# Two tiles of a group in different parts of the array, in both expert stages, and an earlier first fetch

**Profile.** The page is one execution under the profiler, slowest core; times in us unless marked ns, Lnnn a source line. Parts: engine busy times, 40 slices in busy tenths (PEclk is TensorE's granted clock), DMA queues, the critical chain, the costliest instruction groups (busy, mean ns, idle before and its releaser), DMA issues.

```text
span 1198.6 us, 14906 instructions
## 1 busy us (share of the span) xinstructions
PE 1059.4 (88%) x4660; PEld 792.9 (66%) x4660; DVE 738.5 (62%) x1410; ACT 678.0 (57%) x2208; POOL 202.1 (17%) x312
## 2 busy tenths in 40 slices
PE   0225587999999999999999999999999999979998
PEld 0214466788888888888888888855554544446666
DVE  4666677678687677666868575266655663233344
ACT  6888888889898787777878676311111110012233
POOL 1000000000000000010101010133223321117774
PEclk9966779999999999999999999999999999989999
DMA  9999999999999898989999897688898888899920
GB/s 378 428 427 427 424 401 425 383 427 396 411 404 377 356 372 333 374 310 374 335 378 338 354 335 302 225 304 286 301 308 301 295 284 310 275 334 288 296 80 19
DMA packets 76944, 400.70 MB, mean 334 GB/s; under 512 B 10140, under 2 KB 32894, under 8 KB 60480
## 3 DMA queue, kind: packets, MB, share of 16 engines
q1 hardware_dynamic: 55920, 358.56, 78.6%
q0 software_dynamic: 11616, 32.13, 8.0%
q10 hardware_dynamic: 9328, 9.05, 2.6%
HBM read 376.55 MB, written 25.24 MB: 335 GB/s over the span
## 4 chain that ended last, share of the span: by engine, by line
PE 70%; DMA 15%; ACT 11%; DVE 2%; issue 2%; POOL 0%; SPq 0%; DVEq 0%; ACTq 0%
PE bank L915 38%; PE bank L930 22%; DMA raw<-in_adj 12%; ACT discard L595 10%; DMA prod<-sorted_rows 3%; PE bank L1029 1%; PE bank L961 1%; PE bank L1040 1%; PE bank L975 1%; PE bank L1071 1%; PE bank L1055 1%; PE bank L1020 1%; PE bank L969 1%; ACT root L582 0%; DVE prod L716 0%
## 5 line engine op out<-in xcount | busy, mean ns | idle before, releaser
L595 ACT ACTIVATE discard<-raw 128x512 bf16<-128x512 f32 x920 | 564.9, 616 | 56.5 <-DMA raw<-in_adj 55.5
L915 PE MATMUL bank<-turned,g 128*128 128x256 f32 x2120 | 489.3, 387 | 9.9 <-DVE turned L716 9.4
L915 PEld LDWEIGHTS bank<-turned,g 128*128 128x128 f32 x2120 | 409.3, 194 | 68.4 <-DVE turned L716 11.0
L716 DVE STREAM_TRANSPOSE turned<-raw 128x1024 f32<-128x1024 f32 x265 | 308.3, 1210 | 56.6 <-DMA raw<-in_adj 52.8
L930 PE MATMUL bank<-turned,g 128*128 128x512 f32 x608 | 284.4, 607 | 0.8 <-ACT prod L577 0.8
L930 PEld LDWEIGHTS bank<-turned,g 128*128 128x128 f32 x608 | 109.4, 192 | 107.5 <-issue 104.6
L595 ACT ACTIVATION_READ_ACCUMULATOR discard<-raw 128x1 f32 x920 | 172.7, 188 | 0.0
L478 POOL TENSOR_TENSOR pairs<-part 128x16 f32<-128x16 f32 x32 | 6.7, 208 | 670.8 <-ACT discard L595 670.8
L915 PE MATMUL bank<-prod,g 128*128 128x256 f32 x464 | 111.8, 384 | 2.9 <-DVE prod L716 2.9
L915 PEld LDWEIGHTS bank<-prod,g 128*128 128x128 f32 x464 | 88.5, 192 | 16.6 <-DVE prod L716 4.5
L551 POOL DMA_INDIRECT out<-raw,turned x88 | 88.1, 1001 | 62.1 <-DVE raw L856 37.4
(11 more groups left out here) (132 smaller groups left out, 691.9 us busy)
## 6 DMA issues: line engine op xcount, KB each, us to landing
raw<-in_adj SPq DMA_DIRECT2D x128, 2048.0 KB, 10.4
turned<-in_adj_t SPq DMA_DIRECT2D x152, 512.0 KB, 4.8
sorted_rows<-no_row POOLq DMA_DIRECT2D x22, 514.0 KB, 14.3
prod<-sorted_rows ACTq DMA_DIRECT2D x17, 514.0 KB, 5.5
xs<-in_x POOLq DMA_DIRECT2D x32, 256.0 KB, 6.8
raw<-in_pack SPq DMA_DIRECT2D x88, 80.5 KB, 3.2
prod<-sorted_rows SPq DMA_DIRECT2D x5, 514.0 KB, 8.6
out<-raw,turned POOLq DMA_INDIRECT x88, 3.7
```

Of the source, the lines that this page charges most:

```text
L595: nc.scalar.activation(discard[:, k % 2, :], raw[:, n % RAW, i, :], ACT.Copy, accum_out=part[:, s % 2, u, i, q:q + 1])\
L716: nc.vector.transpose(dst, src[:, :, :, p[2] % TQ, :]).then_inc(piece_turned, 1)
L915: ins = nc.tensor.matmul(bank[:, HROWS * u:HROWS * u + HROWS], g[:, t, b, :], slot(p)[:, b, :], start=(b == groups[0] and i in opens), sto ...
```

**Timings so far.**

| what | value |
|---|---|
| median of three runs | 1201.02 us |
| the profiled execution | 1200.28 us, span 1198.6 us |
| TensorE matmul (PE), busy | 1059.4 us, 88% |
| VectorE, ScalarE, GpSimd, busy | 62%, 57%, 17% |
| products of phase 2 (L930), 608 matmuls, 152 products | 284.4 us busy |
| first expert stage (L1029), 176 matmuls | 23.3 us busy |
| second expert stage (L1040), 176 matmuls | 25.4 us busy |
| chain that ended last | PE 70%, DMA 15%, ACT 11% |

**Task.**

```python
def gnn(H, A, W):
    r = A.sum(1) ** -0.5
    return relu((r[:, None] * A * r[None, :]) @ H @ W)

def ffn(x):                                  # 8192 rows of 128
    idx = argmax(x @ router_w.T + router_b, axis=-1)      # one expert a row
    h = relu(einsum('nd,ndh->nh', x, W1[idx]) + b1[idx])
    return relu(einsum('nh,nhd->nd', h, W2[idx]) + b2[idx])

x = x + gnn(layernorm(x), adj, W)
x = x + ffn(layernorm(x))
```

**Patch.** In the first stage tiles 2 and 3 of a group write partitions 64 to 95 of the bank instead of 0 to 31, and in the second stage they contract over partitions 64 to 96 and write a second bank; the order of issue is 0, 2, 1, 3. W2, b1 and b2 are laid out twice in DRAM, for either place, and a tile loads the layout that it needs. ScalarE issues the fetch of the first five tiles, where SyncE did, and asks for later tiles one step sooner; the first group comes three products sooner in the schedule. The declarations of banks are left out of the diff below (`two` is a pair of banks, `ro` its halves).

```diff
--- before.py
+++ after.py
@@ -145,7 +145,7 @@
         step(at + 7, "rank", n)
         step(at + (11 if n < NR - 1 else 10), "mark", n)
     PLACED = at + 10
-    FIRST_GROUP = PLACED + 11
+    FIRST_GROUP = PLACED + 8
     for n in range(NR, STRIPS - 2):
         at = max(ready[n], PLACED + 1)
         step(at, "message", n)
@@ -275,7 +275,7 @@
 
             return row[n % ROW_RING]
 
-        hid_r = [room(TG * P) for _ in range(2)]
+        hid_r = [room(TG // 2 * P) for _ in range(2)]
         RING = 7
         WEIGHTS = RING * TG
         weights = [room(PACKED + 3)[:, 0:PACKED] for _ in range(WEIGHTS)]
@@ -419,13 +425,8 @@
                     tile_expert[0:1, TG * k:TG * k + TG], engines=[mybir.EngineType.SP], min_val=0, max_val=E - 1)
                 for j, e in enumerate(experts_of):
                     sp.dma_start(weights[(TG * k + j) % WEIGHTS],
-                                 pack[bass.ds(e, 1)].rearrange("o p f -> (o p) f")).then_inc(weights_in[k % RING], 16)
-
-            def load_first_tiles():
-                for i in range(ROW_RING):
-                    sp.wait_ge(rows_sorted[i], 16 * B * len(range(i, NR, ROW_RING)))
-                for k in range(TILE_RING):
-                    sp.dma_start(tile[k], sorted_v[k]).then_inc(tile_in[k], 16)
+                                 pack[:, j // 2][bass.ds(e, 1)].rearrange("o p f -> (o p) f"))\
+                        .then_inc(weights_in[k % RING], 16)
 
 
             AHEAD = 6
@@ -435,8 +436,6 @@
                 loads_at.setdefault(min(at, end), []).append(k)
             for i, p in enumerate(phase2):
                 load_piece(p)
-                if i == FIRST_GROUP + AHEAD:
-                    load_first_tiles()
                 for k in loads_at.get(i, []):
                     load_weights(k)
             for n in range(NR, STRIPS):
@@ -635,6 +634,11 @@
                 nc.scalar.activation(hot_t[n % 2], pm[0:3 * E, :], ACT.Copy).then_inc(f_hot, 1)
 
             def group(k):
+                if k == 0:
+                    for i in range(ROW_RING):
+                        act.wait_ge(rows_sorted[i], 16 * B * len(range(i, NR, ROW_RING)))
+                    for i in range(TILE_RING):
+                        act.dma_start(tile[i], sorted_v[i]).then_inc(tile_in[i], 16)
                 if 0 <= k - 1 < GROUPS:
                     act.wait_ge(r_z, k)
                     if k == 1:
@@ -643,12 +647,13 @@
                         act.wait_ge(r_o, k - 2)
                     for j in range(TG):
                         w = weights[(TG * (k - 1) + j) % WEIGHTS]
-                        ins = nc.scalar.activation(hid_r[(k - 1) % 2][0:HID, P * j:P * j + P],
-                                                   rz[0:HID, P * j:P * j + P], ACT.Relu, bias=w[0:HID, HID + D:PACKED])
+                        at, c = P // 2 * (j // 2), P * (j % 2)
+                        ins = nc.scalar.activation(hid_r[(k - 1) % 2][at:at + HID, c:c + P], rz[at:at + HID, c:c + P],
+                                                   ACT.Relu, bias=w[at:at + HID, HID + D:PACKED])
                     ins.then_inc(r_hid, 1)
-                if TILE_RING <= k + 2 < GROUPS:
-                    act.wait_ge(r_res, k + 2 - TILE_RING + 1)
-                    act.dma_start(tile[(k + 2) % TILE_RING], sorted_v[k + 2]).then_inc(tile_in[(k + 2) % TILE_RING], 16)
+                if TILE_RING <= k + 3 < GROUPS:
+                    act.wait_ge(r_res, k + 3 - TILE_RING + 1)
+                    act.dma_start(tile[(k + 3) % TILE_RING], sorted_v[k + 3]).then_inc(tile_in[(k + 3) % TILE_RING], 16)
 
             def experts(n, quarter):
                 if quarter == 0:
@@ -835,7 +840,8 @@
 
                 if n == 0:
                     for k in range(2):
-                        nc.vector.memset(hid_r[k][HID:HID + 1, :], 1.0)
+                        for at in (0, P // 2):
+                            nc.vector.memset(hid_r[k][at + HID:at + HID + 1, :], 1.0)
                 if n == NR - 1:
                     dve.wait_ge(f_tiles_counted, NR)
                     nc.vector.tensor_copy(tile_expert[0:1, :], rz[0:1, 0:GROUPS * TG]).then_inc(f_tile_experts, 1)
@@ -853,9 +859,10 @@
                         dve.wait_ge(res_out[k % RES_RING], 16 * TG * (k // RES_RING))
                     nc.vector.tensor_copy(out_row[:, TG * k:TG * k + TG],
                                           tile[k % TILE_RING][:, :, 2 * D:WIDE].bitcast(U32).rearrange("p k o -> p (k o)"))
-                    nc.vector.scalar_tensor_tensor(res[k % RES_RING].rearrange("p (k f) -> p k f", k=TG),
-                                                   ro[:, :].rearrange("p (k f) -> p k f", k=TG), 0.0,
-                                                   tile[k % TILE_RING][:, :, D:2 * D], ALU.max, ALU.add)\
+                    nc.vector.scalar_tensor_tensor(res[k % RES_RING].rearrange("p (v c f) -> p v c f", v=2, c=2),
+                                                   two[:, :, 0:2 * D].rearrange("p v (c f) -> p v c f", c=2), 0.0,
+                                                   tile[k % TILE_RING][:, :, D:2 * D]
+                                                   .rearrange("p (v c) f -> p v c f", v=2), ALU.max, ALU.add)\
                         .then_inc(r_res, 1)
 
             def experts(n, quarter):
@@ -1025,8 +1032,9 @@
                     pe.wait_ge(r_t, k1 + 1)
                     if k1 >= 1:
                         pe.wait_ge(r_hid, k1)
-                    for j in range(TG):
-                        ins = nc.tensor.matmul(rz[0:HID, P * j:P * j + P], weights_of(k1, j)[:, 0:HID],
+                    for j in (0, 2, 1, 3):
+                        at, c = P // 2 * (j // 2), P * (j % 2)
+                        ins = nc.tensor.matmul(rz[at:at + HID, c:c + P], weights_of(k1, j)[:, 0:HID],
                                                y_tile_t[k1 % 2][:, P * j:P * j + P], start=True, stop=True)
                     ins.then_inc(r_z, 1)
                 if 0 <= k - 2 < GROUPS:
@@ -1036,9 +1044,11 @@
                         pe.wait_ge(r_res, k2)
                     if k2 == 0 and STRIPS - 2 > NR:
                         pe.wait_ge(f_relu, SLICES * (STRIPS - 2 - NR))
-                    for j in range(TG):
-                        ins = nc.tensor.matmul(ro[:, D * j:D * j + D], hid_r[k2 % 2][0:HID + 1, P * j:P * j + P],
-                                               weights_of(k2, j)[0:HID + 1, HID:HID + D], start=True, stop=True)
+                    for j in (0, 2, 1, 3):
+                        at, c = P // 2 * (j // 2), j % 2
+                        ins = nc.tensor.matmul(ro[j // 2][:, D * c:D * c + D],
+                                               hid_r[k2 % 2][at:at + HID + 1, P * c:P * c + P],
+                                               weights_of(k2, j)[at:at + HID + 1, HID:HID + D], start=True, stop=True)
                     ins.then_inc(r_o, 1)
 
             def experts(n, quarter):
@@ -1128,11 +1138,14 @@
     laid["adj"] = np.ascontiguousarray(first.reshape(16, 2, 4, 128, 8, 512))
     laid["adj_t"] = np.ascontiguousarray(again.reshape(16, 16, 2, 128, 2, 512))
 
-    pack = np.zeros((32, 128, 161), np.float32)
-    pack[:, :, 0:32] = laid["L0_ffn_W1"]
-    pack[:, 0:32, 32:160] = laid["L0_ffn_W2"]
-    pack[:, 32, 32:160] = laid["L0_ffn_b2"]
-    pack[:, 0:32, 160] = laid["L0_ffn_b1"]
+
+    pack = np.zeros((32, 2, 128, 161), np.float32)
+    for half in range(2):
+        at = 64 * half
+        pack[:, half, :, 0:32] = laid["L0_ffn_W1"]
+        pack[:, half, at:at + 32, 32:160] = laid["L0_ffn_W2"]
+        pack[:, half, at + 32, 32:160] = laid["L0_ffn_b2"]
+        pack[:, half, at:at + 32, 160] = laid["L0_ffn_b1"]
     laid["pack"] = pack
     arrays, args = {}, []
     for name in ["x", "adj", "adj_t", "pack"] + _INS[2:]:
```

More of the change, by code:

```diff
@@ L317, in gnn_ffn_kernel, with bank @@
         out_row = room2(GROUPS * TG).bitcast(U32)
-        banks = [ctx.enter_context(nc.psum_tensor(f"bank{i}", [P, 512], F32)) for i in range(8)]
+        def bank(name, count):
+            return ctx.enter_context(nc.psum_tensor(name, [P, count, 512], F32))
+        singles = [bank(f"bank{i}", 1) for i in range(4)]
+        two = bank("banks_two", 2)
+        banks = [v[:, 0, :] for v in singles] + [two[:, i, :] for i in range(2)]
+        banks += [bank(f"bank{i}", 1)[:, 0, :] for i in range(6, 8)]
         open_1, open_2 = banks[0:4] + banks[6:8], banks[0:2]
@@ L323, in gnn_ffn_kernel @@
         pm = banks[7]
-        rt, rz, ro = banks[2], banks[3], banks[4]
+        rt, rz, ro = banks[2], banks[3], banks[4:6]
         raw_in = [sem(f"raw_in{i}") for i in range(RAW)]
```

**Estimate beforehand.** It took the nearly full DMA engines as the bound: TensorE alone would gain 17 + 3.6 + 2.5 = 23 us, most of it turning into waits, so about 10 us arrive, giving 1191 us, range 1184 to 1197 us.

**Outcome.** Run time went down by 1.4%.

The changed kernel takes 1184.06 us (median; 1183.14 to 1184.73) beside 1200.58 us of the kernel before in the same runs: 16.5 us less, a ratio of 0.9859 with a 95% interval of 0.9844 to 0.9874. The predicted direction came, the time lies at the low edge of the range, and the gain is well over the 10 us forecast.

The account below looks back on a forecast made before the run.

Parts of the forecast that it names:

- pairing gives 0.8 us a step, 17 us (an assumption between nothing and half): Two expert stages, 2.07 us a group over 22 groups: running tiles side by side was assumed to save 17 us in all.
- the first tile lands near 1047.6 and TensorE waits 3 us there; later waits shrink by 2 to 3 us: First group's start: ScalarE fetches from about 1041, TensorE comes near 1045, 3.6 us gained; later tiles, asked sooner, 2 to 3.
- TensorE alone would gain 23 us: TensorE's path without other limits: 17 from pairing, 3.6 from the first fetch and 2.5 from later waits, 23 us.
- the DMA engines allow only about 10 us: Tile and weight transfers: same bytes, share 1.02 at 1110 to 1120, 4.7 us of room in windows shown, limit near 10.
- GpSimd can gain no more than its own earlier start, 10 to 15 us: GpSimd's scatters, about 8 in 10 us: their gain can't exceed their own earlier start, 10 to 15 us.
- The feared slower way: Expert stages: pairs hold each other up, half a microsecond more per stage, 22 us added, about 1213 us; chance of slower 0.03.

**Why the prediction was right in direction and too small.**

**The main cause.** With two tiles in different parts of the array, the two expert stages take 0.56 and 0.65 us instead of 0.99 and 1.08 us, 18.9 us less over 22 groups. This reaches the end only together with the earlier fetch: pairs alone took 1196.84 us and the fetch alone 1192.87 us, both beside 1198.88 us, gains of 2.0 and 6.0 us, while the whole change gained 16.5 us (1200.58 to 1184.06). The fetch part keeps the tiles ahead of the quicker TensorE: its waits for tiles are 9.9 us before, 15.6 us with pairs alone, 6.5 us with both. Pairs alone also lost about 5 us (an estimate from the lengthened stages) at half the granted clock. With both parts TensorE's path ends 21.9 us sooner, and GpSimd's scatters, which start 13.1 us sooner, now end the program and hold the gain at 16.5 us.

**Step: pairing gives 0.8 us a step, 17 us (an assumption between nothing and half).** Right: 0.86 us, 18.9 us. Eight weight loads of 110 ns each stand in 0.36 us in place of 0.79, so two proceed at once, and they are no quicker singly. The Trainium skill, page "TensorEngine Tiling (Array Packing)", section "Key Properties", says that different tiles of the array can load weights and multiply in parallel; the trace agrees, with a ratio of 0.99 / 0.56 = 1.8 in the first stage.

**Step: the first tile lands near 1047.6 and TensorE waits 3 us there; later waits shrink by 2 to 3 us.** Half right. For the first tile it was too cautious: ScalarE issued the fetch at 1039.27, the first transposes ran at 1045.99, and TensorE waited 0.7 us there instead of 7.0. The later waits did not shrink but grew, from 2.9 to 5.8 us: the next two groups waited about 1.6 us each and a later one 2.0. In all, tile waits fell by 9.9 - 6.5 = 3.4 us where 6.1 was forecast.

**Step: TensorE alone would gain 23 us.** Right: the last vector operation of the dense tail came 21.9 us sooner (1195.37 to 1173.43), and 18.9 + 3.4 = 22.3 us accounts for it. (Both kernels have stretches at the lower clock, 0.70 at 1070 to 1080 after, 0.93 at 1060 to 1070 and 0.85 at 1150 to 1160 before; the sum leaves them out.) The tail itself kept its length, as forecast.

**Step: the DMA engines allow only about 10 us.** This is the step that failed. A share of 1.02 at 329 GB/s was read as full, so most of TensorE's gain was to turn into waits. The same engines moved 357 to 376 GB/s at a share of 1.05 to 1.08 in windows after the change, and 374 to 384 GB/s with the fetch alone, without any pairing; the kernel before had itself moved 363 GB/s in another window (1060 to 1070). With the fetch alone the window of the 329 GB/s moved 368, so in the kernel before it was requests that were short: a tile was asked for when a step of TensorE allowed it, and SyncE asked for the first five at 1050.66 only. With requests sooner the bulk was moved by about 1132, some 18 us before its former end at about 1150, and the waits for tiles fell instead of growing. The limit, taken from a share and from a sum of leftover room in a few windows, wasn't there.

**Step: GpSimd can gain no more than its own earlier start, 10 to 15 us.** Right for the scatters, and they were the true limit, though the prediction didn't use them as one. The first scatter came 13.1 us sooner and the last 12.5 us, and the program's end 15.6 us sooner in the profiled runs. The 3.1 us between is room that GpSimd had before: its last scatter's record ended at 1185.92, and with the 9.6 us that passed behind the last record in the changed kernel it would have ended that program at 1195.5 (an estimate) and not at 1198.6. That the time still came out at the edge of the stated range is owed to this limit and not to the DMA limit that the forecast rested on: it is luck. TensorE's path was done 6.6 us before the program was. Without 8 of the 88 scatters that wait fell to 0.2 us and the time to 1181.1 us; without 16 it was 1180.6 us, beside 1184.51 us of the changed kernel in the same runs. That the scatters end the program is shown by the wait that goes with them; the 2 to 4 us in the time are not clear of the noise.

**The feared slower way**, that tiles in different parts hold each other up, did not appear: the stages take 0.56 and 0.65 us at full clock, and at half the clock (with pairs alone) 1.00 to 1.07 and 1.16 to 1.22 us, about what they took before at full clock.

**What to carry to other kernels.**

Don't take a DMA share near one for a limit. Compare the rate with the highest that the trace shows for a like mix of transfers (here 363 GB/s beside 329), count even that only as a rate that was reached, and ask first whether the engines were waiting for requests. When a stage gets quicker, move the requests for its inputs by as much, or the gain turns into waits; pairs without the earlier fetch lost 5.7 us to them and about 5 us to a lower clock. And add up every engine's own queue from its first possible start to the end, with what passes behind its last record: the scatters, with some 3 us to spare, became the end when the tail moved up by 22.

**What the runs showed of the hardware that was not expected.**

- The order of issue didn't matter for running side by side: 0, 2, 1, 3 and 0, 1, 2, 3 gave stages of 0.56 and 0.57 us. In the trace of the second order the matmuls start in pairs 11 to 14 ns apart, which reads as instructions of the second part starting while those of the first, issued earlier, still wait for their turn.
- After the end of the last scatter's record on GpSimd the program went on for 9.6 us in all three profiled runs that the scatters ended: 1173.39 to 1183.0 and 1172.89 to 1182.5 in two of the changed kernel, and 1183.98 to 1193.6 with pairs alone. The Trainium skill, page "Perfetto Trace Analysis", section "DMA Instruction — SWDGE (GPSIMD)", says that such a record ends with the generation of descriptors and not with the transfer. By that, some time behind the record fits; but the DMA share in the last 7 us of the changed kernel was 0.00. What fills the 9.6 us stays open.
- With pairs alone the granted clock was 0.50 (1.2 GHz) for the whole of 1140 to 1150, behind 10 us in which TensorE was busy for 8.62, and cost about 5 us there. That the waits brought it down isn't shown: in the changed kernel TensorE was busy for 8.27 us of 1130 to 1140 and the clock stayed at 1.00 in the 10 us behind, while at 1070 to 1080, behind a wait of 2.0 us for a tile, it was 0.70.
